# An 8-core attention and mixture-of-experts layer: router moved into the normalisation, x loads on two queues

**Trace summary.** How to read it: one execution, slowest core, us unless ns; L and a number is a source line. 1 busy time by engine, 2 the same in 40 slices (tenths; PEclk the granted TensorE clock), 3 DMA queues, 4 the chain that set the end, 5 groups by cost and what they waited for, 6 DMA issues and landing times.

```text
span 3672.7 us, 37806 instructions; the slowest of 8 cores (3657.9 to 3672.7 us)
## 1 busy us (share of the span) xinstructions
PE 3131.9 (85%) x14868; PEld 1434.6 (39%) x15136; DVE 1098.0 (30%) x1913; ACT 501.9 (14%) x679; POOL 257.4 (7%) x300
## 2 busy tenths in 40 slices
PE   2296455575999999999999999999999999999990
PEld 0143222231444444444444444444444444444440
DVE  4633322233223322422232232224222322322242
ACT  0000233310220011011101200210111022011100
POOL 0010000000110011011001100110110011001000
PEclk8698555576999999999999999999999999999995
DMA  3340000013631434063215415340632154143105
GB/s 123 82 56 1 1 1 1 1 24 33 82 38 15 67 37 41 1 81 37 27 29 64 41 12 69 35 41 1 81 36 28 28 64 41 12 69 36 17 1 183
DMA packets 310575, 150.14 MB, mean 41 GB/s; under 512 B 285296, under 2 KB 287728, under 8 KB 306296
## 3 DMA queue, kind: packets, MB, share of 16 engines
q0 software_dynamic: 305056, 113.86, 27.4%
q1 hardware_dynamic: 5344, 33.83, 2.7%
HBM read 252.53 MB, written 8.45 MB: 71 GB/s over the span
## 4 chain that ended last, share of the span: by engine, by line
PE 85%; DVE 4%; ACT 4%; DMA 4%; issue 2%; DVEq 0%; SPq 0%; ACTq 0%; POOL 0%; POOLq 0%
PE pd L674 24%; PE pb L716 24%; PE pd L680 24%; ACT exp L528 4%; PE pd L521 3%; DMA xs<-xT 2%; PE pb L539 2%; PE pd L416 2%; PE pd L383 1%; PE pb L383 1%; PE pd L599 1%; PE pb L599 1%; DVE SUM L622 1%; PE pb L617 1%; DVE ob L750 1%
## 5 line engine op out<-in xcount | busy, mean ns | idle before, releaser
L674 PE MATMUL pd<-xn,w0sl 128*128 128x512 bf16 x4014 | 962.2, 380 | 26.2 <-DVE SUM L723 12.7
L680 PE MATMUL pd<-xn,w1sl 128*128 128x512 bf16 x4014 | 961.1, 379 | 4.3
L716 PE MATMUL pb<-act,W2T 128*128 128x512 bf16 x4014 | 882.7, 379 | 19.4 <-DVE act L695 15.1
L695 DVE SCALAR_TENSOR_TENSOR act<-pd,b0cols,sil 128x512 bf16<-128x512 f32 x512 | 384.4, 751 | 1411.5 <-ACT sil L689 1411.5
L689 ACT ACTIVATE sil<-pd,b1cols 128x512 bf16<-128x512 f32 x512 | 351.8, 687 | 2217.4 <-PE pd L680 2217.4
L674 PEld LDWEIGHTS pd<-xn,w0sl 128*128 128x128 bf16 x4096 | 400.7, 98 | 508.3 <-issue 27.9
L716 PEld LDWEIGHTS pb<-act,W2T 128*128 128x128 bf16 x4096 | 400.6, 98 | 501.5 <-issue 21.0
L680 PEld LDWEIGHTS pd<-xn,w1sl 128*128 128x128 bf16 x4096 | 401.1, 98 | 484.4 <-issue 1.9
L721 DVE TENSOR_TENSOR tmpb<-pb,gwb 128x512 f32<-128x512 f32 x256 | 177.1, 692 | 527.5 <-PE pb L716 527.5
L539 PE MATMUL pb<-V,exp 128*128 128x65 bf16 x960 | 73.0, 240 | 181.8 <-ACT exp L528 181.8
L186 POOL DMA_DIRECT2D w0sl<-w0T x128 | 112.1, 876 | 1636.4 <-PE pd L680 1511.3
(11 more groups left out here) (73 smaller groups left out, 644.0 us busy)
## 6 DMA issues: line engine op xcount, KB each, us to landing
w0sl<-w0T POOLq DMA_DIRECT2D x128, 256.0 KB, 4.4
w1sl<-w1T POOLq DMA_DIRECT2D x128, 256.0 KB, 5.7
W2T<-w2T POOLq DMA_DIRECT2D x8, 4096.0 KB, 29.7
xs<-xT SPq DMA_DIRECT2D x24, 1024.0 KB, 6.1
outT<-ob SPq DMA_DIRECT2D x8, 1024.0 KB, 4.8
qksl<-wqkvT POOLq DMA_DIRECT2D x16, 256.0 KB, 4.3
gwb<-gw_scratch POOLq DMA_DIRECT2D x8, 512.0 KB, 30.4
vsl<-wqkvT POOLq DMA_DIRECT2D x2, 1024.0 KB, 15.3
```

The source lines that it names most:

```text
L674: step("tensor", lambda t, s=slot, dt=dt, tc=tc, par=par: t.matmul(pb[par * 2][:], w0sl[s][:, dt * 128:(dt + 1) * 128], xn[dt][:, tc * 512 ...
L680: h_mm_done[(e, ht)] = step("tensor", lambda t, s=slot, dt=dt, tc=tc, par=par: t.matmul(pb[par * 2 + 1][:], w1sl[s][:, dt * 128:(dt + 1) * ...
L695: act_evac[(e, i)] = step("vector", lambda v, ht=ht, tc=tc, par=par, bcol=bcol: v.scalar_tensor_tensor(out=act[ht][:, tc * 512:(tc + 1) * ...
L716: b_last_mm = step("tensor", lambda t, ht=ht, dt=dt, tc=tc, bk=bk: t.matmul(pb[bk][:], W2T_sb[:, ht * D + dt * 128:ht * D + dt * 128 + 128 ...
```

**Starting point.**

| what | value |
|---|---|
| time before, median of 3 runs | 3680.63 us (lowest 3679.37) |
| the profiled execution, its own time | 3674.23 us |
| its span on the slowest core | 3672.7 us |
| PE busy | 3131.9 us (85%) |
| DVE busy, ACT busy | 1098.0 us (30%), 501.9 us (14%) |
| stretch 76 to 110 us (statistics), PE busy | 0.00 of 34 us |
| stretch 110 to 151.5 us (normalising), DVE busy | 36.91 of 41.5 us, granted clock 0.50 |
| stretch 334 to 434 us (router, first attention), PE busy | 31.93 us, granted clock 0.52 |
| stretch 3600 to 3672 us (last adds), DVE busy, DMA share | 16.05 us, 0.58 |
| one DVE operation over 128x2048 f32 (L288, L353, L354, L750) | 2.29 us |
| one DVE copy of 128x2048 f32 to bf16 (L287) | 1.23 us |
| one ACT operation over 128x1024 f32 (L528) | 1.11 us |

**Task.**

```python
xn = layernorm(x)                                   # x (8, 2048, 1024) f32
x = x + local_attention(xn, w_qkv, b_qkv, w_proj, b_proj) + ffn(xn)
# ffn: 8 experts, the top 2 of each token weighted by a softmax
logits = xt @ gate_w.T + gate_b                     # (tokens, 8)
top_v, top_i = jax.lax.top_k(logits, 2)
h0 = einsum('td,ehd->eth', xt, w0) + b0
h1 = einsum('td,ehd->eth', xt, w1) + b1
out_all = einsum('eth,edh->etd', h0 * silu(h1), w2) + b2
w = softmax(top_v, axis=-1)
out = (w * take(out_all, top_i)).sum()
```

**Patch.** The router's logits are accumulated in stage 0, from an f32 copy `xn32` of each normalised tile with f32 gate weights; ACT casts that copy to the bf16 `xn`. The loop over 16 token tiles becomes one pass over all 128 columns. The square of the sums stage goes from DVE to ACT. Odd x tiles are loaded from the scalar (ACT) queue. In the last stage `xs5` lies where the expert weights `w0sl`/`w1sl` were, so its loads wait for the last first-layer matmul, `a7_done`, instead of `b_last_mm`; `ob` moves into the old `act` space.

```diff
+    xn32 = [sb(f"xn32_{i}", [128, T], F32, OB + 56 * KB + i * 8 * KB) for i in range(2)]
...
-    xs5 = [sb(f"xs5_{i}", [128, T], F32, OB + 32 * KB + i * 8 * KB) for i in range(2)]
-    ob = [sb(f"ob{i}", [128, T], F32, OB + 48 * KB + i * 8 * KB) for i in range(2)]
+    xs5 = [sb(f"xs5_{i}", [128, T], F32, OB + 128 * KB + i * 8 * KB) for i in range(2)]
+    ob = [sb(f"ob{i}", [128, T], F32, OB + 32 * KB + i * 8 * KB) for i in range(2)]
...
-    dma("gpsimd", dcg, gateWT_sb[:], gateWT_in[:, :].rearrange("(a p) e -> p a e", p=128))
+    dma("sync", dcq, gateWT32[:], gateWT_in[:, :].rearrange("(a p) e -> p a e", p=128))
...
-        rec.wait("sync", cv, xfree[slot])
-        xload[slot] = dma("sync", dxs[slot], xs[slot][:], xT_in[dt * 128:(dt + 1) * 128, :])
+        qeng = "sync" if dt % 2 == 0 else "scalar"
+        rec.wait(qeng, cv, xfree_v[slot])
+        rec.wait(qeng, cs, xfree_s[slot])
+        xload[slot] = dma(qeng, dxs[slot], xs[slot][:], xT_in[dt * 128:(dt + 1) * 128, :])
...
-        step("vector", lambda v, s=slot: v.tensor_copy(xb_sb[:], xs[s][:]))
-        xfree[slot] = step("vector", lambda v, s=slot: v.tensor_tensor(xsq_sb[:], xs[s][:], xs[s][:], ALU.mult), cv)
+        xfree_v[slot] = step("vector", lambda v, s=slot: v.tensor_copy(xb_sb[:], xs[s][:]), cv)
+        rec.wait("scalar", dxs[slot], xload[slot])
+        if dt >= 1:
+            rec.wait("scalar", ct, sums_done)
+        xfree_s[slot] = step("scalar", lambda s_, s=slot: s_.activation(
+            out=xsq_sb[:], in_=xs[s][:], func=AF.Square), cs)
...
-        step("vector", lambda v, s=slot: v.tensor_tensor(xtmp[:], xs[s][:], m_b[:], ALU.subtract), dr=True)
-        xfree[slot] = step("vector", lambda v, dt=dt: v.tensor_tensor(xn[dt][:], xtmp[:], r_b[:], ALU.mult), cv, dr=True)
+        xfree_v[slot] = step("vector", lambda v, s=slot: v.tensor_tensor(
+            xtmp[:], xs[s][:], m_b[:], ALU.subtract), cv, dr=True)
+        rec.wait("vector", ct, lgdone[slot])
+        rec.wait("vector", cs, xncopy[slot])
+        x32d[slot] = step("vector", lambda v, s=slot: v.tensor_tensor(
+            xn32[s][:], xtmp[:], r_b[:], ALU.mult), cv, dr=True)
+        rec.wait("scalar", cv, x32d[slot])
+        xncopy[slot] = step("scalar", lambda s_, s=slot, dt=dt: s_.activation(
+            out=xn[dt][:], in_=xn32[s][:], func=AF.Copy), cs)
+        rec.wait("tensor", cv, max(x32d[slot], stats_done))
+        rec.wait("tensor", dcq, consts_q)
+        for tt in range(NTT):
+            first = (dt == 0 and tt == 0)
+            last_mm = (dt == NDT - 1 and tt == NTT - 1)
+            lgdone[slot] = step("tensor", lambda t, s=slot, tt=tt, dt=dt, first=first, last_mm=last_mm: t.matmul(
+                pd[0][:, tt * 8:(tt + 1) * 8], xn32[s][:, tt * 128:(tt + 1) * 128],
+                gateWT32[:, dt * 8:(dt + 1) * 8],
+                start=first, stop=last_mm),
+                ct if tt == NTT - 1 else None) or lgdone[slot]
...
+    step("vector", lambda v: v.tensor_tensor(l3, lpsum_ap, lbias_ap, ALU.add), dr=True)
+    step("vector", lambda v: v.tensor_reduce(
+        mxs[:].rearrange("p (t o) -> p t o", o=1), l3, mybir.AxisListType.X, ALU.max), dr=True)
...
+    e1_done = step("scalar", lambda s: s.activation(out=e1s[:], in_=d21s[:], func=AF.Exp), cs)
...
+    gw_done = step("vector", lambda v: v.tensor_tensor(
+        gw_sb[:].rearrange("p (t e) -> p t e", e=8),
+        gwpf[:].rearrange("p (t e) -> p t e", e=8), rd3, ALU.mult), cv, dr=True)
...
-    for tt in range(NTT):
-        for dt in range(NDT):
-            last = (tt == NTT - 1 and dt == NDT - 1)
-            lg_mm_done = step("tensor", lambda t, tt=tt, dt=dt: t.matmul(
-                pb[4][:, tt * 8:(tt + 1) * 8], xn[dt][:, tt * 128:(tt + 1) * 128],
-                gateWT_sb[:, dt * 8:(dt + 1) * 8],
-                start=(dt == 0), stop=(dt == NDT - 1)), ct if last else None) or lg_mm_done
...
-    for tt in range(NTT):
-        sl = slice(tt * 8, (tt + 1) * 8)
-        step("vector", lambda v, sl=sl: v.max(out=m8_sb[:], in_=l_sb[:, sl]), dr=True)
...
-        gw_done = step("vector", lambda v, sl=sl: v.scalar_tensor_tensor(
-            out=gw_sb[:, sl], in0=p8_sb[:], scalar=rden_sb[:], in1=mask_sb[:],
-            op0=ALU.mult, op1=ALU.mult), cv, dr=True)
...
+    a7_done = h_mm_done[(NE - 1, NHT - 1)]
     for dt in range(NDT):
         slot = dt % 2
-        rec.wait("sync", cv, add_done[slot])
-        rec.wait("sync", ct, b_last_mm)
-        xload[slot] = dma("sync", dxs[slot], xs5[slot][:], xT_in[dt * 128:(dt + 1) * 128, :])
+        qeng = "sync" if dt % 2 == 0 else "scalar"
+        rec.wait(qeng, cv, add_done[slot])
+        rec.wait(qeng, ct, a7_done)
+        xload[slot] = dma(qeng, dxs[slot], xs5[slot][:], xT_in[dt * 128:(dt + 1) * 128, :])
```

More of the change, by code:

```diff
@@ L98, in build_program @@
     gateb_sb = sb("gatebs", [128, NE], F32, o); o += 32
-    gateWT_sb = sb("gateWTs", [128, NE * NDT], BF16, o); o += 128
+    gateWT32 = sb("gateWT32", [128, NE * NDT], F32, o); o += 256
     id_f32 = sb("idf32", [128, 128], F32, o); o += 512
@@ L273, in build_program @@
         rec.wait("vector", dcg, consts_g)
-        finish_debug([b0cols, b1cols, bvb, gateb_sb, gateWT_sb, b2sb, id_f32, bqkv_cols])
+        finish_debug([b0cols, b1cols, bvb, gateb_sb, gateWT32, b2sb, id_f32, bqkv_cols])
         return finalize()
     xload = [0, 0]
-    xfree = [0, 0]
+    xfree_v = [0, 0]
+    xfree_s = [0, 0]
     sums_done = 0
@@ L286, in build_program @@
             rec.wait("vector", ct, sums_done)
-        step("vector", lambda v, s=slot: v.tensor_copy(xb_sb[:], xs[s][:]))
-        xfree[slot] = step("vector", lambda v, s=slot: v.tensor_tensor(xsq_sb[:], xs[s][:], xs[s][:], ALU.mult), cv)
-        rec.wait("tensor", cv, max(xfree[slot], v_ones))
+        xfree_v[slot] = step("vector", lambda v, s=slot: v.tensor_copy(xb_sb[:], xs[s][:]), cv)
[4 more added lines that the diff above has]
+            out=xsq_sb[:], in_=xs[s][:], func=AF.Square), cs)
+        rec.wait("tensor", cv, max(xfree_v[slot], v_ones))
+        rec.wait("tensor", cs, xfree_s[slot])
         for c in range(NTC):
@@ L346, in build_program @@
         return finalize()
+    x32d = [0, 0]
+    lgdone = [0, 0]
+    xncopy = [0, 0]
     for dt in range(NDT):
         slot = dt % 2
-        rec.wait("sync", cv, xfree[slot])
-        xload[slot] = dma("sync", dxs[slot], xs[slot][:], xT_in[dt * 128:(dt + 1) * 128, :])
+        qeng = "sync" if dt % 2 == 0 else "scalar"
+        rec.wait(qeng, cv, xfree_v[slot])
+        rec.wait(qeng, cs, xfree_s[slot])
+        xload[slot] = dma(qeng, dxs[slot], xs[slot][:], xT_in[dt * 128:(dt + 1) * 128, :])
@@ new lines, in build_program @@
+    lg_mm_done = lgdone[(NDT - 1) % 2]
+    lshf = st_a[:, 0:128]
+    p8f = st_a[:, 128:256]
+    maskf = st_a[:, 256:384]
+    gwpf = st_a[:, 384:512]
+    mxs = st_b[:, 0:16]
+    m2s = st_b[:, 16:32]
+    d21s = st_b[:, 32:48]
+    e1s = st_b[:, 48:64]
+    dens = st_b[:, 64:80]
+    rdens = st_b[:, 80:96]
+    l3 = l_sb[:].rearrange("p (t e) -> p t e", e=8)
+    rec.wait("vector", ct, lg_mm_done)
+    rec.wait("vector", dcg, consts_g)
+    lbias_ap = gateb_sb[:, None, :].broadcast_to([128, NTT, NE])
@@ new lines, in build_program @@
+    lpsum_ap = pd[0][:, 0:128].rearrange("p (t e) -> p t e", e=8)
+    step("vector", lambda v: v.tensor_tensor(l3, lpsum_ap, lbias_ap, ALU.add), dr=True)
+    step("vector", lambda v: v.tensor_reduce(
+        mxs[:].rearrange("p (t o) -> p t o", o=1), l3, mybir.AxisListType.X, ALU.max), dr=True)
+    mx3 = mxs[:, :, None].broadcast_to([128, NTT, NE])
+    step("vector", lambda v: v.tensor_tensor(
+        maskf[:].rearrange("p (t e) -> p t e", e=8), l3, mx3, ALU.is_equal), dr=True)
+    step("vector", lambda v: v.scalar_tensor_tensor(
+        out=lshf[:].rearrange("p (t e) -> p t e", e=8),
+        in0=maskf[:].rearrange("p (t e) -> p t e", e=8), scalar=-1e30, in1=l3,
+        op0=ALU.mult, op1=ALU.add), dr=True)
@@ new lines, in build_program @@
+    step("vector", lambda v: v.tensor_reduce(
+        m2s[:].rearrange("p (t o) -> p t o", o=1),
+        lshf[:].rearrange("p (t e) -> p t e", e=8), mybir.AxisListType.X, ALU.max), dr=True)
+    d21_done = step("vector", lambda v: v.tensor_tensor(d21s[:], m2s[:], mxs[:], ALU.subtract), cv, dr=True)
+    rec.wait("scalar", cv, d21_done)
+    e1_done = step("scalar", lambda s: s.activation(out=e1s[:], in_=d21s[:], func=AF.Exp), cs)
+    m23 = m2s[:, :, None].broadcast_to([128, NTT, NE])
+    step("vector", lambda v: v.tensor_tensor(
+        lshf[:].rearrange("p (t e) -> p t e", e=8), l3, mx3, ALU.subtract), dr=True)
@@ new lines, in build_program @@
+    lsh_done = step("vector", lambda v: v.tensor_tensor(
+        maskf[:].rearrange("p (t e) -> p t e", e=8), l3, m23, ALU.is_ge), cv, dr=True)
+    rec.wait("scalar", cv, lsh_done)
+    p8_done = step("scalar", lambda s: s.activation(out=p8f[:], in_=lshf[:], func=AF.Exp), cs)
+    rec.wait("vector", cs, e1_done)
```

(43 more changed lines are left out.)

**Forecast.** The PE-bound experts stay as they were; the change acts on serial stretches where PE is mostly idle. Router -30, end -30, normalising +21 and sums +3 give -36 us, or 3644 us, range 3620 to 3668.

**Effect.** Run time went down by 1.4%.

The changed kernel takes 3629.04 us (median of 8 runs) against 3680.44 us: a ratio of 0.9862, 95% interval 0.9849 to 0.9875, so 51 us or 1.4% faster. The profiled execution took 3630.71 us, its span on the slowest core (core 0) is 3628.6 us.

The account below looks back on a forecast made before the run.

Parts of the forecast that it names:

- Router, saved 30 us: Router: one batched pass of about 7 us replaces the 41.8 us logits and gate loop; last tile's bare gate matmuls cost 5.
- End, saved 30 us: Last stage: tiles 0 and 1 load under the experts, later ones in pairs of about 14 us; 47 us instead of 78.
- two concurrent loads (8 to 10 us): Last stage: the two loads of a tile pair, run together, take 8 to 10 us of the pair's about 14 us.
- Normalising, lost 21 us: Normalising loop: odd loads queue behind ACT's cast and lose prefetch; 17.7 us a pair, about 62 us instead of 41.
- the f32 matmuls hide behind the rest of the loop: Normalising loop: f32 gate matmuls, at most 9.6 us a tile, stay off the chain or nearly.
- The strongest counter-case: Normalising loop: if an f32 gate matmul costs 1 us, PE sets 16 us a tile, 128 us in all, time about 3720 us.
- Sums, lost 3 us: Sums stage: a pair of tiles takes 15 us instead of 14, costing 3 us in all.
- two squares, PE 3.8 us, and the odd load: Sums stage: two squares of 2 us, PE 3.8 us and an odd load of 6 to 8 us give 15 us a pair.

**Why the prediction was right, and where it was not.**

The forecast was 3644 us, range 3620 to 3668; the time is 3629. The direction holds and the time lies in the range. But of the four terms the last stage was 10 us too high a saving, the sums had the wrong sign (14 us off), and the normalising loop was right only in sum. The first two errors work against each other, so that the measured terms add up to nearly the forecast ones, -39 us against -36; that closeness is luck.

**What made the kernel faster.** Three serial stretches in which PE is mostly idle became shorter, the router, the last stage and the sums, and a fourth, the normalising loop, became longer. The largest part is the router: 16 rounds of tiny DVE and ACT operations became one pass. Put into the old kernel by itself, in its old place, that pass brought 3680 to 3643 us and cut the 38.5 us from the logits to the first transpose to 5.3. All else in the change together is worth another 14 us. The last stage (load, add, store of each tile) gave 20 us and the sums over the features 11. The normalising loop lost 21 of this again. The experts, 2686 us before and 2684 us after, did not change.

**Router, saved 30 us: right.** The forecast was one pass of about 7 us for the loop, and 5 us for the last tile's gate matmuls. From the gate matmuls that nothing hides to the end of the router's cast, 60.8 us became 31.7. The pass took 5 us instead of the estimated 7, the last tile's bare f32 matmuls 7 instead of 5. The move into the normalising loop did not contribute: in the old place, behind the V projection, the batched router took 27.7 us. DVE and ACT operations over 128 columns cost 0.29 us, hardly more than those over 8 (0.15 to 0.29 us); here the same comparison against the second-highest logit, over 8 columns before and over 128 with the batched pass:

```profile
343.12 0.23 DVE L463 TENSOR_SCALAR mask<-lsb,m 128x8 f32<-128x8 f32 x1
...
340.08 0.29 DVE L478 TENSOR_TENSOR gs_a<-lsb,gs_b 128x128 f32<-128x128 f32 x1
```

So the 16 rounds, 3.5 us for the first and 2.2 to 2.7 us for each other one, were nearly all price per operation and hand-over between the two engines: six DVE operations of together 1.1 us, two on ACT of together 0.6 us, the rest gaps. The Trainium skill, "VectorE: DVE Perf Modes", section "The TRN2 errata — SBUF-src ops pay a fixed extra latency per instruction", says that operations of VectorE and ScalarE that read SBUF run slower than specified by a fixed cost per instruction, not by a constant factor. The trace agrees in so far as the size hardly counts, 0.29 us for 128 columns and 0.23 us for 8; no run here can show the specified time.

**End, saved 30 us: mis-sized, it was 20.** The step that failed is "two concurrent loads (8 to 10 us)". Beside two stores they took 13.0, 12.9 and 10.3 us, and a pair of tiles 18.1, 18.1 and 15.5 us on the slowest core (14.5 to 15.1 on core 6), not 14. One load beside one store already had the DMA engines busy at 0.86 and 295 GB/s; the pair ran at 1.00 and 340 GB/s, then at 0.75 and 178 GB/s. With these loads on one queue, in series, the kernel took 3649 us, 20 us more. Of the 15.7 us by which its adds stretch out, 7.4 are tile 1's load, which no longer ran under the experts, and 8.3 the three pairs. Tile 0's early load is worth another 5 us: with the whole stage put back the kernel took 3655 us. What limits the pairs is only argued: the DMA engines were at a full share, but core 6 moved 365 GB/s at that share and was done after 10.1 us, so traffic of the other cores remains a rival. The Trainium skill, "DMA: Bandwidth & Descriptors", section "Issuing engines are not separate DMA queues", says that transfers from all issuing engines share the same 16 DMA engines and interleave; that agrees with the share of 1.00.

**Normalising, lost 21 us: right in sum, by two errors that cancel.** The forecast was that the odd tiles, now loaded from ACT's queue, lose their prefetch: cast, load and four DVE operations in series, 17.7 us a pair. The loop from the first subtraction to the last multiplication took 61.8 us, 62 forecast. But the load does not wait for the end of ACT's cast: in the timeline of the changed kernel it is issued 0.02 us after the cast begins.

```profile
119.59 1.91 ACT L374 ACTIVATE xn<-xn 128x2048 bf16<-128x2048 f32 x1 [2.86 <-DVE xn L371]
119.61 0.34 ACTq L187 DMA_DIRECT2D xs<-xT  x1
```

So a pair took 15.5 to 15.9 us instead of 17.7. And the 62 us count three such pairs and a first one of 9.2 us without a load (3 x 17.7 + 9.2), as if tile 1 were prefetched. It was not: its load too stands behind a cast in program order and went out at 103.72. There were four bare loads, not three. What the queue costs was shown by putting this loop's loads back on the sync queue: 3622 us, only 7 us less, since the f32 gate matmuls (6.96 us a tile, without a gap) are the next limit. With these in bf16 as well it was 3603 us. The forecast that the f32 matmuls hide behind the rest of the loop was right: PE worked 13.8 us in each pair of 15.5 to 15.9. The strongest counter-case, 1 us for each f32 matmul and about 3720 us, did not come: one took 0.44 us. By its own terms that case gives 3644 + 128 - 62 = 3710 us, not 3720.

**Sums, lost 3 us: wrong, 11 us were gained.** The step that failed is the sum of a pair, "two squares, PE 3.8 us, and the odd load", 15 us; it was 10.8. The odd load is issued as the even tile's square begins, and flies while ACT squares and PE sums that tile; I had put them one behind the other. What is left is one load, one square and one tile's sums (5.8 + 1.9 + 2.9 us). The gain is the square on ACT, 1.92 us beside DVE's copy, instead of DVE's copy of 1.23 us and then this:

```profile
60.59 2.21 DVE xsq L288
```

Of the 11 us, 1.3 are the first load, which landed sooner. With the loads of this stage back on the sync queue and the square left on ACT it was shorter still, 42.8 us instead of 47.3 (57.4 before).

The terms as measured, -29 - 20 + 21 - 11, make -39 us. With about 4 us between the first attention matmul and the experts' end, whose cause is not settled, that is about the 43.5 us between the two profiled executions. The medians differ by 51 because the profiled execution of the kernel before was 6 us shorter than its median and that of the changed kernel 2 us longer; this is scatter between executions.

**What to carry to other kernels.**

A serial loop of tiny operations is priced by the count of operations (here 38.5 us became 5.3): batch it first, wherever it stands, and test that alone before moving it. A load that is issued by a computing engine stands in that engine's program order, so it loses its prefetch when the operation ahead of it waits for data; keep prefetches on a queue that has nothing else to wait for. When one limit is taken away, look for the next one before naming the gain: here the prefetch was worth 7 us with f32 gate matmuls and the bf16 matmuls another 19.

**What the runs showed of the hardware that was not expected.**

- ACT's sequencer issues a DMA while the operation ahead of it still runs: it went out at 119.61 us, against a cast that began at 119.59 and lasted 1.91 us.
- A matmul with f32 weights of 128x128 and 8 moving columns took 0.44 us, in bf16 0.036 us (0.58 us for 16), a factor of 12 at a granted clock of 0.50. The weight load alone went from 104 to 332 ns per record, with two records per f32 matmul. The Trainium skill, "TensorE: Matmul & The Clock Gate", section "Weight-path perf modes — Fast Weight Load (FWL) and DoubleRow", says that the fast weight load is used for 128 weights of a type other than FP32; the trace agrees in direction with these 104 and 332 ns.
- Two loads beside two stores held a DMA share of 1.00 only for the first half of their 13 us (340 GB/s); in the second half it was 0.75 and 178 GB/s. On another core of the same execution the same pair moved 365 and then 310 GB/s and took 10.1 us.
